# One more turn of depth in the first attention: the rotated q and k are transposed a turn later

**Profiler page.** The page is one execution under the profiler, slowest core; times in us unless marked ns, Lnnn a source line. Parts: engine busy times, 40 slices in busy tenths (PEclk is TensorE's granted clock), DMA queues, the critical chain, the costliest instruction groups (busy, mean ns, idle before and its releaser), DMA issues.

```text
span 909.1 us, 27342 instructions
## 1 busy us (share of the span) xinstructions
PE 778.7 (86%) x9832; PEld 599.8 (66%) x9832; DVE 655.3 (72%) x1562; ACT 458.5 (50%) x1085; POOL 328.9 (36%) x327
## 2 busy tenths in 40 slices
PE   3699999999998899999979999999998750588881
PEld 2477777777776798989847777777776640355550
DVE  5888888888887575555368899999985588456651
ACT  2366566666656332323447777777776740123220
POOL 3445555655552050000023333333321110568763
PEclk9999999999999899999989999999999885799996
DMA  8432111111111700000001111111110399565542
GB/s 244 136 111 66 46 43 49 49 46 43 52 46 39 239 15 0 0 0 0 7 18 31 35 37 40 36 37 35 35 30 25 106 359 264 154 129 86 86 64 34
DMA packets 72604, 65.29 MB, mean 72 GB/s; under 512 B 26224, under 2 KB 67568, under 8 KB 72560
## 3 DMA queue, kind: packets, MB, share of 16 engines
q1 hardware_dynamic: 66416, 55.27, 20.4%
q0 software_dynamic: 6144, 9.44, 6.1%
HBM read 42.07 MB, written 14.22 MB: 62 GB/s over the span
## 4 chain that ended last, share of the span: by engine, by line
PE 55%; issue 17%; DVE 12%; POOL 6%; DMA 4%; ACT 3%; SPq 1%; POOLq 0%; DVEq 0%; ACTq 0%
PE bank L654 7%; PE bank L692 6%; PE bank L974 3%; PE bank L951 3%; PE bank L939 3%; PE bank L1004 3%; PE bank L343 3%; PE bank L1569 3%; PE bank L1011 3%; POOL rot L298 2%; PE bank L921 2%; PE bank L963 2%; PE bank L987 2%; PE bank L404 2%; DMA out<-e_add,e_to 2%
## 5 line engine op out<-in xcount | busy, mean ns | idle before, releaser
L887 POOL TENSOR_TENSOR g_k_bd<-g_k_t,head_mask 128x512 f32<-128x512 f32 x32 | 33.5, 1046 | 162.9 <-ACT g_k_t L1047 162.9
L343 PE MATMUL bank<-ident,sub 128*128 128x128 f32 x512 | 80.8, 281 | 5.1 <-ACT pr_t L451 3.0
L298 POOL TENSOR_TENSOR rot<-part_a,part_b 128x512 f32<-128x512 f32 x32 | 41.2, 1287 | 119.7 <-DVE part_b L561 119.7
L451 ACT ACTIVATE pr_t<-bank 128x512 f32<-128x512 f32 x128 | 76.2, 596 | 9.8 <-PE bank L343 7.7
L708 ACT ACTIVATE f_hid<-bank,b 128x128 f32<-128x128 f32 x128 | 36.5, 368 | 86.3 <-PE bank L654 86.3
L550 DVE TENSOR_TENSOR sub<-bank,top 128x2048 f32<-128x2048 f32 x32 | 73.3, 2291 | 3.9
L546 DVE TENSOR_REDUCE top<-bank 128x32 f32<-128x2048 f32 x32 | 73.0, 2280 | 2.6 <-PE bank L331 2.5
L343 PEld LDWEIGHTS bank<-ident,sub 128*128 128x128 f32 x512 | 56.6, 141 | 20.7 <-issue 9.4
L901 POOL TENSOR_TENSOR xres<-xres,g_out_bias 128x256 f32 (+1 forms) x32 | 23.3, 729 | 117.7 <-DVE g_xn L1105 117.7
L654 PE MATMUL bank<-f_xs_t,w 128*128 128x128 f32 x512 | 64.4, 280 | 0.0
L654 PEld LDWEIGHTS bank<-f_xs_t,w 128*128 128x128 f32 x512 | 60.3, 194 | 5.0 <-ACT f_hid L708 4.6
(11 more groups left out here) (218 smaller groups left out, 2015.2 us busy)
## 6 DMA issues: line engine op xcount, KB each, us to landing
table<-r_row SPq DMA_DIRECT2D x16, 320.0 KB, 8.2
e_first_gu<-in_experts_in SPq DMA_DIRECT2D x6, 768.0 KB, 7.0
sums<-mixed SPq DMA_DIRECT2D x64, 64.0 KB, 1.9
parts_o<-mixed SPq DMA_DIRECT2D x64, 64.0 KB, 1.9
out<-xres SPq DMA_DIRECT2D x32, 128.0 KB, 1.7
e_w_gu<-in_experts_in SPq DMA_DIRECT2D x5, 768.0 KB, 7.6
xres<-in_x SPq DMA_DIRECT2D x2, 1152.0 KB, 10.4
e_first_d<-in_experts_out SPq DMA_DIRECT2D x6, 384.0 KB, 8.7
```

Of the source, the lines that this page charges most:

```text
L298: pool.tensor_tensor(rot[:, v, :], part_a[:, v, :], part_b[:, v, :], ALU.add).then_inc(a_rot, 1)
L343: m = pe.transpose(b_pr[:, j * P:(j + 1) * P], sub[:, v, cols], k.ident[:, :])
L451: act.activation(pr_t[:, e, :, :].rearrange("p j q -> p (j q)"), b_pr[:, :], ACT.Exp).then_inc(a_exp, 1)
```

**Timings so far.**

- Time, median of 3 runs: 909.86 us (907.06 to 911.03)
- Profiled execution: 910.91 us, span 909.1 us
- Busy over the span: PE, DVE: 778.7 us (86%), 655.3 us (72%)
- Busy over the span: ACT, POOL: 458.5 us (50%), 328.9 us (36%)
- Turns of the first attention: 32 tiles

**Computes.**

```python
x = x + _L0_xattn_ref(_layernorm(x, axis=-1), ctx_1024, pos, pos, Wq, Wkv, Wout, bout)
...
q = (x @ Wq).reshape(b, n, N_HEADS, HEAD_DIM)
k, v = jnp.split(ctx @ Wkv, 2, axis=-1)
...
q = apply_axial_rope(q, pos_map)
k = apply_axial_rope(k, ctx_pos_map)
logits = jnp.einsum('bqhd,bkhd->bhqk', q, k) * scale
w = jax.nn.softmax(logits, axis=-1)
attn = jnp.einsum('bhqk,bkhd->bqhd', w, v).reshape(b, n, N_HEADS * HEAD_DIM)
return attn @ Wout + bout
```

**Modification.** The pipe gets a seventh turn (`DEPTH0`). The add that makes `rot` stays in turn n for tile n-1, but its transposes and all that follows them (their copy, the spread keys, scores, values, transposes of scores, output) come one turn later: tile n-2 where it was n-1, and so on to n-6 where it was n-5. The transposes now wait for the add of an earlier turn, and for VectorE's reading of the newest q and k from the bank (`a_rope`). The queries' matmuls move ahead of the fourth transposes of the scores, the keys' matmul behind them; the signal that q and k are there (`a_qk`) is given by the keys. The loads of the values come two turns later in the queue, and a wait of each load on its own earlier transfer goes. The turns behind the loop, and what is woven into them, move by one; the cut parts of the diff are of these kinds and change of indices alone.

```diff
@@ -26,7 +26,7 @@
 VW0 = 4 * HD0
 HALF0 = 2 * (NHP0 // 2) * VW0
 EXPERT_SEMS = 25
-DEPTH0 = 6
+DEPTH0 = 7
 ROPE_BASE = 10000.0
 TWO_PI = 2.0 * np.pi
 ROUND = 12582912.0
...
@@ -289,30 +291,30 @@
             pool.wait_ge(a_weights, 16 * len(weights))
 
             def step(n, i, u, on):
-                t, tk, g = n, n - 1, n - 5
+                t, tk, th, g = n, n - 1, n - 2, n - 6
                 v = 1 - u
                 if on[1]:
                     pool.wait_ge(a_rope, 2 * tk + 2)
                     if later(tk, 2):
                         pool.wait_ge(a_rotT, tk - 1)
                     pool.tensor_tensor(rot[:, v, :], part_a[:, v, :], part_b[:, v, :], ALU.add).then_inc(a_rot, 1)
-                if on[5]:
+                if on[6]:
                     pool.wait_ge(a_rcp, g + 1)
                     pool.wait_ge(a_parts, 32 * g + 32)
                     if later(g, 2):
                         pool.wait_ge(a_out, g - 1)
-                    pool.tensor_tensor(att_t[:, v, :, :].rearrange("p c q -> p (c q)"), parts_o[:, v, :], sums[:, v, :],
+                    pool.tensor_tensor(att_t[:, u, :, :].rearrange("p c q -> p (c q)"), parts_o[:, u, :], sums[:, u, :],
                                        ALU.mult).then_inc(a_att, 1)
                 if on[0]:
                     pool.wait_ge(a_xn, t + 1)
                     pool.tensor_tensor(tile_of(k.xres, t), tile_of(k.xres, t), bo[:, :], ALU.add).then_inc(a_bias, 1)
-                if on[1]:
-                    pool.wait_ge(a_qkt, tk + 1)
-                    if later(tk, 2):
-                        pool.wait_ge(a_s, tk - 1)
+                if on[2]:
+                    pool.wait_ge(a_qkt, th + 1)
+                    if later(th, 2):
+                        pool.wait_ge(a_s, th - 1)
                     pool.tensor_tensor(
-                        k_bd[:, v, :, :, :, :].rearrange("p c b h s -> p (c b) h s"),
-                        qk_t[:, v, KC:2 * KC, :].rearrange("p c (b a s) -> p (c b) a s", b=2, a=1).to_broadcast([P, 2 * KC, HR0, S]),
+                        k_bd[:, u, :, :, :, :].rearrange("p c b h s -> p (c b) h s"),
+                        qk_t[:, u, KC:2 * KC, :].rearrange("p c (b a s) -> p (c b) a s", b=2, a=1).to_broadcast([P, 2 * KC, HR0, S]),
                         head_mask[:, :].rearrange("p (a h e) -> p a h e", a=1, e=1).to_broadcast([P, 2 * KC, HR0, S]),
                         ALU.mult).then_inc(a_kbd, 1)
             return step
@@ -359,19 +361,21 @@
                 return m
 
             def step(n, i, u, on):
-                t, tk, a, w, g = n, n - 1, n - 2, n - 3, n - 5
+                t, tk, th, a, w, g = n, n - 1, n - 2, n - 3, n - 4, n - 6
                 v = 1 - u
+                if on[4]:
+                    turn(w, u, 0)
                 if on[3]:
-                    turn(w, v, 0)
+                    scores(a, v)
                 if on[2]:
-                    scores(a, u)
-                if on[1]:
-                    pe.wait_ge(a_rot, tk + 1)
+                    pe.wait_ge(a_rot, th + 1)
+                    if on[1]:
+                        pe.wait_ge(a_rope, 2 * tk + 2)
                     for c in range(2 * KC):
-                        m = pe.transpose(b_qk[:, c * P:(c + 1) * P], rot[:, v, c * P:(c + 1) * P], k.ident[:, :])
+                        m = pe.transpose(b_qk[:, c * P:(c + 1) * P], rot[:, u, c * P:(c + 1) * P], k.ident[:, :])
                     m.then_inc(a_rotT, 1)
-                if on[3]:
-                    turn(w, v, 1)
+                if on[4]:
+                    turn(w, u, 1)
                 if on[0]:
                     pe.wait_ge(a_xn, t + 1)
                     if later(t, DEPTH0):
@@ -379,50 +383,51 @@
                     for c in range(KC):
                         m = pe.transpose(b_turn[:, c * P:(c + 1) * P], xn[:, u, c * P:(c + 1) * P], k.ident[:, :])
                     m.then_inc(a_xnT, 1)
+                if on[4]:
+                    values(w, u, 0)
                 if on[3]:
-                    values(w, v, 0)
-                if on[2]:
-                    pe.wait_ge(vals_done[u], 16 * i)
-                    if on[1]:
-                        pe.wait_ge(a_qkt, tk + 1)
+                    pe.wait_ge(vals_done[v], 16 * (i - 1 + u))
+                    if on[2]:
+                        pe.wait_ge(a_qkt, th + 1)
                     if later(a, 1):
                         pe.wait_ge(a_vbd, 2 * a)
                     for b in range(2):
                         for h in range(2):
                             m = pe.matmul(b_qk[64 * h:64 * h + 64, 0:D].rearrange("p (f b m) -> p b f m", f=2, b=2)[:, b],
-                                          vals_in[:, u, b * S:(b + 1) * S], wv[:, h, :], start=True, stop=True)
+                                          vals_in[:, v, b * S:(b + 1) * S], wv[:, h, :], start=True, stop=True)
                     m.then_inc(a_v, 1)
-                if on[3]:
-                    turn(w, v, 2)
-                if on[5]:
+                if on[4]:
+                    turn(w, u, 2)
+                if on[6]:
                     pe.wait_ge(a_att, g + 1)
                     if on[0]:
                         pe.wait_ge(a_xnTc, t + 1)
                     if later(g, 1):
                         pe.wait_ge(a_x1, g)
                     for c in range(KC):
-                        m = pe.matmul(b_turn[:, D:2 * D], att_t[:, v, c, :], wo[:, c, :], start=(c == 0), stop=(c == KC - 1))
+                        m = pe.matmul(b_turn[:, D:2 * D], att_t[:, u, c, :], wo[:, c, :], start=(c == 0), stop=(c == KC - 1))
                     m.then_inc(a_out, 1)
                 if on[0]:
                     if not later(t, 1):
                         pe.wait_ge(a_weights, 16 * len(weights))
+                    pe.wait_ge(a_xnTc, t + 1)
+                    if on[3]:
+                        pe.wait_ge(a_vbd, 2 * a + 2)
+                    elif on[2]:
+                        pe.wait_ge(a_qkt, th + 1)
+                    elif on[1]:
+                        pe.wait_ge(a_rope, 2 * tk + 2)
+                    for c in range(KC):
+                        pe.matmul(b_qk[:, 0:D], xn_t[:, u, c, :], wq[:, c, :], start=(c == 0), stop=(c == KC - 1))
+                if on[4]:
+                    turn(w, u, 3)
+                if on[0]:
                     pe.wait_ge(keys_done[u], 16 * (i + 1))
-                    if on[2]:
-                        pe.wait_ge(a_vbd, 2 * a + 2)
-                    elif on[1]:
-                        pe.wait_ge(a_qkt, tk + 1)
-                    pe.matmul(b_qk[:, D:2 * D], keys_in[:, u, :], wk[:, :], start=True, stop=True)
-                if on[3]:
-                    turn(w, v, 3)
-                if on[0]:
-                    pe.wait_ge(a_xnTc, t + 1)
-                    for c in range(KC):
-                        m = pe.matmul(b_qk[:, 0:D], xn_t[:, u, c, :], wq[:, c, :], start=(c == 0), stop=(c == KC - 1))
-                    m.then_inc(a_qk, 1)
-                if on[3]:
-                    values(w, v, 1)
-                    values(w, v, 2)
-                    values(w, v, 3).then_inc(a_pv, 1)
+                    pe.matmul(b_qk[:, D:2 * D], keys_in[:, u, :], wk[:, :], start=True, stop=True).then_inc(a_qk, 1)
+                if on[4]:
+                    values(w, u, 1)
+                    values(w, u, 2)
+                    values(w, u, 3).then_inc(a_pv, 1)
             return step
 
         def scalar(act):
...
@@ -458,15 +463,15 @@
                     if later(f, 2):
                         act.wait_ge(a_att, f - 1)
                     act.activation(mixed[:, :, :].rearrange("p f q -> p (f q)"), b_o[:, :], ACT.Copy).then_inc(a_mixed, 1)
-                if on[3]:
+                if on[4]:
                     exps(0)
-                if on[1]:
-                    act.wait_ge(a_rotT, tk + 1)
-                    if later(tk, 2):
-                        act.wait_ge(a_s, tk - 1)
-                        act.wait_ge(a_kbd, tk - 1)
-                    act.activation(qk_t[:, v, :, :].rearrange("p c q -> p (c q)"), b_qk[:, :], ACT.Copy).then_inc(a_qkt, 1)
-                if on[3]:
+                if on[2]:
+                    act.wait_ge(a_rotT, th + 1)
+                    if later(th, 2):
+                        act.wait_ge(a_s, th - 1)
+                        act.wait_ge(a_kbd, th - 1)
+                    act.activation(qk_t[:, u, :, :].rearrange("p c q -> p (c q)"), b_qk[:, :], ACT.Copy).then_inc(a_qkt, 1)
+                if on[4]:
                     exps(1)
                 if on[0]:
                     act.wait_ge(a_xnT, t + 1)
...
@@ -529,7 +534,8 @@
             row_shifts(dve, k, EARLY_X_SUMS, first_x)
 
             def step(n, i, u, on):
-                t, a, g = n, n - 2, n - 5
+                t, a, g = n, n - 3, n - 6
+                v = 1 - u
                 if on[0]:
                     if later(t, 2):
                         dve.wait_ge(a_xnT, t - 1)
```

(48 more changed lines are left out.)

**Effect.** Faster: a run takes 0.86% less time than it did.

| | before | after |
|---|---|---|
| Time, median of 7 runs | 911.99 us (907.06 to 922.17) | 900.94 us (900.37 to 906.23) |
| Span of the profiled execution | 909.1 us | 898.8 us |
| A steady turn of the first attention | 8.36 us | 7.96 us |

The ratio after to before is 0.9914, with a 95% interval from 0.9889 to 0.9940: of 909.86 us that is 7.8 us less, between 5.5 and 10.1. Two of the seven runs of the kernel before took 922 us, in a slower state; the ratio goes by the fast runs alone.

What follows compares the result with a forecast made beforehand. TensorE was taken to set the turn, with one regular gap. Closing it saves 9 to 13 us, the longer pipe adds 1 to 3 us of idle time, net about 9 us less: 900.5 us, range 893 to 907.

Steps and rivals of the forecast that it cites:

- The length of a turn: Steady part: closing the gap before the transposes takes 0.40 us off TensorE's 8.35 us turn, leaving about 7.95 us.
- The new wait is already satisfied: Before the transposes: VectorE's reading of the bank for the newest tile is over 0.9 us before the scores end.
- VectorE follows: Steady turn: without its 0.92 us of waiting VectorE needs 7.43 us, so it keeps up with TensorE.
- The order of queries and keys: Around the fourth transposes: ScalarE's third exponential gets more time, VectorE's start stays where it was; no size given.
- The cost of the longer pipe: Filling and draining: one turn more with the same work; one more draining turn may add 1 to 3 us idle.
- The sum: 26 to 32 turns lose 9 to 13 us, ends add 1 to 3 us idle; net about 9 us less.

**Why the prediction was right, and which term was mis-sized.**

**The main cause.** The gain is the closed gap ahead of the transposes of the rotated q and k. Before, TensorE ended its scores and then waited, 0.26 us in one turn and 0.40 us in the next, for GpSimd's add of 1.27 us, which could begin only when VectorE had read the newest q and k. After, the transposes take a sum that was made a turn earlier, and the idle time ahead of them from 100 to 240 us went from 5.7 us to 0.0. That this, and not something else in the change, is the cause was shown by putting the wait for the newest add, and nothing else, back into the changed kernel: a steady turn went from 7.96 to 8.42 us, the gap returned (6.7 us in the same stretch), and the time from 900.9 to 916.4 us, above that of the kernel before.

**The length of a turn: right, in part by luck.** The prediction took the gap of one turn, 0.40 us, off a turn of 8.35 us and said 7.95 us. Measured over 25 turns it went from 8.36 to 7.96 us. But the idle time of the gap was 0.34 us a turn on average, as the next turn had only 0.26. The other 0.06 us is not idle time in the rows: the scores and the transposes stand closer. From the start of the one to the start of the other it was 1.38 and 1.52 us before and is 1.05 us after, where the profile ends the scores 1.12 us after their start. The turn ahead of the one that the prediction read, in the kernel before:

```profile
159.90 1.12 PE L331 MATMUL bank<-k_bd,qk_t 32*64 32x256 f32 x32
...
161.28 0.66 PE L371 MATMUL bank<-ident,rot 128*128 128x128 f32 x4 [0.26 <-POOL rot L298]
```

**The new wait is already satisfied: right.** The prediction said that VectorE's reading of the bank, for which the transposes still wait, is over 0.9 us before the scores end. In the kernel after it ended at 165.29 and the scores at 166.52, 1.2 us apart.

**VectorE follows: right.** The prediction said that VectorE, the next busiest engine, needs 7.43 us a turn and so keeps up. In the kernel after it still waits 0.51 us a turn for q and k, which leaves 7.45 of 7.96 us. For another change of this kind little is left: TensorE is busy for 39.49 of 40 us, so hardly a gap is there to be closed.

**The order of queries and keys: right that VectorE's start stays; the time given to the exponential bought nothing.** The prediction said that queries ahead of the fourth transposes of the scores give ScalarE's third exponential more time, that keys behind them leave VectorE's start where it was, and put no term for either into the sum. With the old order put back into the deep pipe a turn was 7.96 us, as with the new one, and VectorE waited 8.9 us for q and k from 100 to 240 us, against 9.1 us. With the new order alone in the pipe of six turns a turn was 8.36 us, as before.

**The cost of the longer pipe: mis-sized, and in another place than said.** The prediction said that one more turn of draining would add 1 to 3 us of idle time. The kernel that has all of the change except that its transposes wait for the newest add shows the cost, by marks on GpSimd's timeline against the kernel before: the first add 0.55 us sooner, filling 3.10 us shorter, draining 7.44 us longer, 3.8 us in sum. The extra turn of draining is not idle: in the kernel after it lasts 6.94 us, and TensorE is busy for 6.74 of them, with work that filling had before. TensorE's idle time in draining was 6.01 us before and 6.42 us with the wait put back (6.02 us after the change). What was lost lies in filling, which became shorter by less than the work that left it: its idle time grew from 11.08 to 13.50 us. Together with the first add that is 2.3 us of idle time at the two ends, inside the 1 to 3 us; the other 1.5 us is busy time, the same 1058 matmuls of filling and draining taking 78.43 us instead of 76.92. In filling the granted clock was 0.93 on average against 0.97; that this is the reason was not tried. The 3.8 us rest on one execution of each kernel. Held against the pipe of six turns with the new order, where all three stretches came out shorter than in the kernel before, the same marks give 6.2 us.

**The sum: right in its outcome, while both of its terms came out larger than their middle.** From the kernel with the wait put back to the kernel after, the first mark behind the attention, a sum of weights that GpSimd makes in the second layer, comes 324.26 - 310.07 = 14.2 us sooner. Of this, 1.5 us is what that kernel's turns are longer than those of before; 12.7 us is the gap, over the steady turns and those at the ends, at the upper edge of the 9 to 13 us of the prediction. Less the 3.8 us of the pipe that is 8.9 us, where the prediction said about 9. This 8.9 us is no second measurement: it is by how much the mark came sooner than in the kernel before (318.96 against 310.07), and the kernel with the wait put back only parts it into two terms. That the two errors cancel, and the sum came so close, is luck. The measured times say 7.8 us less (5.5 to 10.1); the median is 900.94 us where 900.5 us was forecast.

The Trainium skill, in "Perfetto Trace Analysis", section "Optimization Strategy", advises to find the gaps on the most contended engine and what releases them, and says of a gap that repeats that it can mean too little SBUF or PSUM for the next tile. The trace agrees with the first half: TensorE, the busiest engine, had a gap of 0.34 us a turn with the add as its releaser. The second half was not the case here: the two buffers of the rotated q and k and their one PSUM bank are the same after, and the gap went from 5.7 to 0.0 us by using them a turn later.

**What to carry to other kernels.**

Where the engine that sets a turn waits each turn for a short step of an engine that has time, use that step's result a turn later: the step keeps its place and its time, and only its distance grows. Price it as the gap times the turns, less what the two ends cost. Here that was 0.40 us a turn against 3.8 us, about half of a light turn, so some ten turns paid for the depth (sixteen, if the ends cost 6.2 us) and 32 left 8.9 us; in another kernel the ends have to be read anew. Do not price the draining alone: its extra turn is work that filling no longer has, so look at what both ends together add. Before something is given a new order because a releaser is named in a row, ask whether the idle time is there with another releaser too.

**What the runs showed that was not expected.**

In the kernel before there was idle time ahead of the weight loads of the products with the values, 8.2 us over 17 turns, and the profile named ScalarE's exponential for most of it. The groups from 100 to 240 us of the kernel before, first the products themselves:

```profile
L357 PE MATMUL bank<-pr_t,v_bd 128*32 128x64 f32 x1088 | 22.2, 222 | 0.0
...
L357 PEld LDWEIGHTS bank<-pr_t,v_bd 128*32 128x32 f32 x1080 | 16.7, 110 | 8.2 <-ACT pr_t L451 5.3 <-issue 2.9
```

With the queries' matmuls moved ahead of the fourth transposes of the scores and the keys' behind them, alone, in the pipe of six turns (the second line is that of the rotated transposes):

```profile
L357 PEld LDWEIGHTS bank<-pr_t,v_bd 128*32 128x32 f32 x1044 | 16.2, 109 | 8.5 <-issue 8.5
...
L371 PE MATMUL bank<-ident,rot 128*128 128x128 f32 x68 | 11.1, 286 | 5.6 <-POOL rot L298 5.6
```

With that order undone in the pipe of seven turns:

```profile
L359 PEld LDWEIGHTS bank<-pr_t,v_bd 128*32 128x32 f32 x1136 | 17.5, 109 | 8.8 <-ACT pr_t L457 6.0 <-issue 2.9
...
L375 PE MATMUL bank<-ident,rot 128*128 128x128 f32 x72 | 11.8, 286 | 0.0
```

Given more time by the new order, the exponential is no longer named, but the idle time is the same: 5.3 + 2.9 = 8.2 us over 17 turns before and 8.5 us with the new order, all of it "issue", while the turn stayed at 8.36 us. In the deep pipe with the old order the exponential is named again (6.0 us), and the turn stays at 7.96 us. So the exponential did not set the turn, though it was named as a releaser. Ahead of the products themselves TensorE had no idle time in any of these kernels (0.0 us). What the weight loads do wait for stays open.

In the changed kernel with the wait for the newest add put back, the transposes begin 0.15 us after the add's end (165.32 + 1.27 = 166.59 against 166.74), where the kernel before began them 0.06 us after it (168.29 + 1.27 = 169.56 against 169.62), and its turn is 8.42 us against 8.36. It waits there twice in a row on the same semaphore, the kernel before once; that this is the cause was not tried by itself.
